# One layer of a graph network: VectorE scales the gathered rows ahead of the nodes' bias sum instead of behind it

**Profiler page.** One profiled execution on the slowest core, in us unless ns is written; L12 is line 12 of the kernel. 1 busy time (PEld: TensorE's weight loads), 2 busy tenths in 40 slices (PEclk: granted clock), 3 DMA queues, 4 the chain that ended last, 5 costly groups with the idle time before them and its releaser, 6 DMA issues.

```text
span 6520.1 us, 124499 instructions
## 1 busy us (share of the span) xinstructions
PE 4487.1 (69%) x24961; PEld 3159.8 (48%) x24961; DVE 4188.6 (64%) x11602; ACT 2384.5 (37%) x4915; POOL 4679.1 (72%) x4343
## 2 busy tenths in 40 slices
PE   9802776776888777776988855558888887886000
PEld 7602666665555444444655534444554555664000
DVE  9913998887444788785776659994444447997000
ACT  6501554554444211111221124435555554554000
POOL 6767776776766578776877777757776776665777
PEclk9956887877999888888999975559999998887555
DMA  8994776776777555556876659987776777886111
GB/s 129 132 54 112 211 211 187 207 206 187 216 216 217 116 81 85 78 81 112 157 147 132 132 133 268 266 253 204 210 206 195 211 210 209 246 246 199 46 46 41
DMA packets 1434339, 1075.07 MB, mean 165 GB/s; under 512 B 906210, under 2 KB 1087778, under 8 KB 1434236
## 3 DMA queue, kind: packets, MB, share of 16 engines
q1 hardware_dynamic: 1107820, 931.20, 49.7%
q0 software_dynamic: 225952, 141.24, 17.1%
q10 hardware_dynamic: 100464, 1.61, 2.7%
HBM read 710.83 MB, written 391.04 MB: 169 GB/s over the span
## 4 chain that ended last, share of the span: by engine, by line
POOL 22%; issue 12%; DMA 9%; DVE 7%; PE 2%; SPq 2%; DVEq 1%; POOLq 0%; ACT 0%; ACTq 0%
POOL stack L712 11%; DMA T<-summed,idx_sum 5%; POOL T L698 5%; POOL out_rows L679 4%; DVE nres L1501 2%; DVE key L1564 1%; DMA T<-res 1%; DMA T<-nres 1%; DMA FA<-res 1%; DVE res L1479 1%; DVE nres L1487 1%; POOL T L692 1%; DVE res L1473 1%; DVE nres L1551 1%; DVE nstat_var L1522 1%
## 5 line engine op out<-in xcount | busy, mean ns | idle before, releaser
L815 PE MATMUL bank<-eye,stack 128*128 128x128 f32 x2744 | 518.2, 321 | 936.1 <-DVE idx_src_own L1363 297.0
L1564 DVE TENSOR_TENSOR_SCAN key<-side,key,bank 64x512 f32<-64x512 f32 x686 | 870.5, 1269 | 272.7 <-PE bank L913 251.9
L712 POOL DMA_INDIRECT stack<-G,idx_src_own x784 | 758.2, 967 | 320.8 <-issue 260.0
L712 POOL DMA_INDIRECT stack<-T,idx_src_own x784 | 747.9, 954 | 295.0 <-issue 294.7
L815 PEld LDWEIGHTS bank<-eye,stack 128*128 128x128 f32 x2744 | 356.2, 163 | 1041.4 <-issue 1040.6
L941 PE MATMUL bank<-wide,brows 128*68 128x512 f32 (+5 forms) x1568 | 694.1, 593 | 0.2 <-ACT brows L1086 0.2
L1051 ACT ACTIVATE wide_n<-bank 128x512 f32<-128x512 f32 x686 | 412.0, 601 | 573.3 <-PE bank L825 560.7
L698 POOL DMA_INDIRECT V<-summed,idx_sum x294 | 475.0, 1616 | 194.6 <-issue 128.6
L698 POOL DMA_INDIRECT T<-summed,idx_sum x294 | 467.2, 1589 | 198.4 <-DMA T<-summed,idx_sum 101.7
L1043 ACT ACTIVATE key<-bank 64x512 f32<-64x512 f32 x686 | 406.2, 592 | 309.8 <-PE bank L815 291.7
L662 POOL DMA_INDIRECT wide_rows<-in_x,edge_i x392 | 391.7, 999 | 168.4 <-issue 114.0
(11 more groups left out here) (279 smaller groups left out, 10393.9 us busy)
## 6 DMA issues: line engine op xcount, KB each, us to landing
side<-same_d SPq DMA_DIRECT2D x784, 128.0 KB
T<-nres SPq DMA_DIRECT2D x294, 256.0 KB
nrows<-T SPq DMA_DIRECT2D x294, 256.0 KB
src_rows<-src_d SPq DMA_DIRECT2D x196, 256.0 KB
shared<-T SPq DMA_DIRECT2D x196, 256.0 KB
G<-nres SPq DMA_DIRECT2D x196, 256.0 KB
nrows<-G SPq DMA_DIRECT2D x196, 256.0 KB
T<-res SPq DMA_DIRECT2D x294, 128.0 KB
```

Of the source, the lines that this page charges most:

```text
L712: pool.indirect_dma_start(into[q][:, j, 0:w], None, table[p.fwd], bass.IndirectOffsetOnAxis(idx_all[p.fwd_idx][:, cols[j]], 0)).then_inc(g ...
L815: last = T.transpose(tile_of(bank[b][0:width, :], j), stack[q][:, j, 0:width], eye[:, :])
L1564: V.tensor_tensor_scan(key[b][0:D, :], side[q][:, :], a, key[1 - b][0:D, EG - 1:EG], p.agg[0], p.agg[1]).then_inc(s["agg_ready"].sem, 1)
```

**Old kernel.**

| what | before |
|---|---|
| time, median of 3 (lowest to highest) | 6517.67 us (6514.2 to 6518.33) |
| time of the profiled execution / its span | 6521.85 us / 6520.1 us |
| PE, DVE, ACT, POOL busy in the span | 69%, 64%, 37%, 72% |
| first and last start of `mrows` (L1459, one for each group of `l2a`) | 1622.8 us, 2161.0 us |
| `l2a` between 1700 and 2100 us: VectorE instructions that wait for L904, times | 71 |

**Reference program.**

```python
def _graphconv_left(x, s, d, n):
    deg = jnp.maximum(segment_sum(ones_like(s), s, n), 1.0)
    msg = (x / deg[:, None])[s]
    return segment_sum(msg, d, n)

def _sage_layer(x, s, d, n, W, b, use_activation):
    agg = _graphconv_left(x, s, d, n)
    h = concatenate([x, agg], axis=1) @ W + b
    return relu(h) if use_activation else h

x = _sage_layer(x, src, dst, n, W1, b1, True)     # the layer of this change
x = _sage_layer(x, dst, src, n, W2, b2, True)
x = _sage_layer(x, usrc, udst, n, W3, b3, False)
```

**Modification.** On VectorE in phase `l2a`, `receive` (group g+4) and `add_up_nodes` (group g+1) change places in the iteration. No instruction is added, removed or resized, no buffer and no wait changes.

```diff
                     elif p.hidden:
-                        order = [(a["scan"], scan), (a["post"], message_rows), (a["post"], add_up_nodes),
-                                 (a["receive"], receive)]
+                        order = [(a["scan"], scan), (a["post"], message_rows), (a["receive"], receive),
+                                 (a["post"], add_up_nodes)]
```

**Estimate beforehand.** With TensorE's wait for the scaling gone, GpSimd's gathers were to bound l2a: 0.56 to 0.61 us less a group over about 95 steady groups, 53 to 58 us, less a little for fill and drain, giving 6465 us, range 6455 to 6488.

**Outcome.** New time over old: 0.9913, so faster.

| what | before | after |
|---|---|---|
| time, median of 20 runs each (lowest to highest) | 6549.98 us (6514.2 to 6572.98) | 6474.75 us (6454.95 to 6532.32) |
| ratio of the times, 95% interval | | 0.9913 (0.9893 to 0.9933) |
| span of the profiled execution | 6520.1 us | 6462.5 us |
| bias sum of the nodes in this phase (L1487), first and last start | 1624.9, 2162.1 us | 1625.5, 2109.8 us |
| the same, over its 97 steps: one group | 5.54 us | 4.99 us |

The change makes the kernel faster by 0.7 to 1.1% (the quotient of the two medians alone would be 0.9885, which lies outside the interval). The three runs of before that were known first lie at the fast end of the twenty, so the time of before is 32 us higher here than in the table ahead of the prediction. Both times spread by 59 us and more from run to run; a difference of a few us can be read only inside one phase of a trace.

A forecast was written before the change was run, and what follows sets the result against it.

The forecast's parts named there:

- how the wait was made: VectorE, phase l2a: scaling stands behind the nodes' bias sum, which waits for L904's end; TensorE's transpose waits 0.64 us a group.
- one wait: TensorE, phase l2a: all idle time is the stack's transpose waiting for VectorE's scaling, 72 times, 46.1 us in 400.
- the next bound: GpSimd in l2a, running free: four gathers take 4.94 to 4.97 us, so a group takes 4.95 to 5.0.
- also starts earlier: VectorE in l2a: the scan behind the bias sum starts earlier too; no size given.
- where the scaling would run: VectorE's 1.55 us hole after mrows: scaling ends near 1909.7, a microsecond before L904, stack ready some 2.5 us sooner.
- TensorE's own need: TensorE in l2a: without the wait a group needs 4.91 us; with no idle time left it is busy 98%.
- clock and DMA: Phase l2a: granted clock might fall from 1.00 to 0.85; DMA share rises from 0.75 to about 0.84, perhaps costing some gain.
- The feared way to end slower: TensorE's clock granted 0.85: 4.91 us becomes 5.78 a group, or 6540 us; chance of slower by over 0.2%: 0.03.

**Why the prediction found the gain, and where it was wrong.**

**The main cause.** In the kernel before, TensorE waited 46.1 us in every 400 us of the phase, 0.64 us a group, for VectorE's scaling of the stack, which stood behind a bias sum that itself waited for TensorE. With the scaling ahead of that sum the wait was 0.3 us in 400, a group took 4.99 us instead of 5.54, and the phase 52.9 us less. The prediction named this wait, its cause and its size, and took 53 to 58 us off. Measured were 52.9 us in the phase, 57.6 us between the two spans, and 0.87% of the time in the timed runs (interval 0.67 to 1.07%, that is 44 to 70 us of 6549.98).

**Right: how the wait was made.** By the prediction TensorE's own work made VectorE's scaling late: the scaling stood behind the sum, and the sum needed the end of the nodes' last matmul (L904). In the trace the chain is L904's end, sum 0.69 us, gap 0.43, scaling 0.42, start of the transpose 0.35, against the node matmuls and transposes that TensorE still had (L864 and L825). With the old order and the scaling done one group further ahead, and with the scaling ahead of the sum but still held until L904 had ended, no wait of the transpose for the scaling was left.

**Wrong: that this wait was the only thing the order cost.** The prediction called TensorE's idle time "one wait" and took the next bound to be GpSimd once it was gone; it mentioned the scan behind the sum only in passing ("also starts earlier"). With the old order kept and the scaling merely done one group further ahead, TensorE's wait for the scaling was gone, but a group took 5.16 us, not 5.0: TensorE now waited 33.0 us in 400 ahead of L838, the edges' first matmul, for the scan. The old order makes two loops through VectorE, one through sum, scaling and transpose (5.54 us), a second through sum, scaling and scan (5.16 us on average where it was the one that held, 5.48 in the longest of four kinds of group). Putting the scaling ahead of the sum shortens both, since more of the scaling then runs before L904 ends and less between L904 and the scan. With the scaling ahead of the sum but held until L904 had ended, a group took 5.32 us and TensorE waited 44.3 us in 400 for the scan: the second loop gets shorter only where the scaling runs before L904 ends. Only the first loop can be seen as a wait in the kernel before. The second can be worked out from its timeline:

```profile
1912.20 1.27 DVE L1564 TENSOR_TENSOR_SCAN key<-side,key,bank 64x512 f32<-64x512 f32 x1
```

L904 started at 1909.54 and the scan ended at 1913.47; where a scan is waited for, L838 follows it by 0.15 us and the next L904 follows L838 by 0.98. Together that is 5.06 us, less than the first loop by 0.5 and more than GpSimd's 4.97. The same sum over four groups in a row of that trace (from 1881.83 on: 5.12, 5.06, 5.40 and 5.22 us) gives 5.20, an estimate of what the first cure alone leaves; 5.16 was measured. The forecast of 4.95 to 5.0 us a group came true because the change cures both, not because the one wait was all; that part is luck.

**Wrong: where the scaling would run.** The prediction placed it right behind mrows, to end a microsecond before L904 "so that it delays nothing", with the stack ready 2.5 us sooner. It did not run there. With the change it waited 110.5 us in 400 for gathered rows, 1.4 us a time. In one group of the trace it ended at 1906.44 when L904 had ended at 1905.94, and the sum started 0.42 us behind L904 where 0.03 to 0.16 is usual; only 26 of some 80 sums in those 400 us still waited for L904 (71 before). The prediction had seen that GpSimd would set the pace, but not that an engine which sets the pace keeps the step that takes its data waiting in each group, and, in an in-order list, all that stands behind it; in this trace that was the sum and the scan. About half of TensorE's remaining wait, 16.1 us in 400 ahead of L838, comes from this. The other half does not: with one gather of four left out, and no wait of the scaling for rows, 7.5 us in 380 stayed, 0.40 us in every fourth group, where the scan starts a third of a microsecond later behind the sum than in the others (0.79 us instead of 0.44 to 0.49). The kernel's loop holds four groups; that the turn of the loop makes the difference is not shown by a run of its own.

**Right: the next bound.** GpSimd's gathers were forecast to set it at 4.94 to 4.97 us a group, and the group took 4.99. With one gather of four left out, the changed kernel took 4.87 us a group and TensorE was busy 97% of the time; the kernel before, with the same gather left out, took 5.52 us and the ratio was 1.0002 (0.9983 to 1.0021). So the gathers bound the changed kernel and did not bound the one before; an earlier release of GpSimd's buffers was not what the change paid with. The Trainium skill, "DMA: Bandwidth & Descriptors", section "SWDGE vs HWDGE vs iDMA", says that for a DMA issued from GpSimd a program on its cores computes the descriptors. The traces agree with such a cost in the engine itself: one gather took 0.944 us of GpSimd and 0.30 us of issue gap, at a DMA share of 0.75 as of 0.83.

**Off in size: TensorE's own need.** The prediction took 4.91 us a group from TensorE's busy time, and so 98% busy after the change; it was 94.9%. With the changed kernel and three gathers of four, four groups in a row took 4.86, 4.88, 4.72 and 5.16 us with a wait of 0.40 in the last, which leaves 4.80 us a group. Busy spans of matmuls add up less where one follows the other at once: in one group of the changed kernel the node transposes ran until 1907.23 by their record, while the transpose of the stack started at 1907.07. The Trainium skill, "Perfetto Trace Analysis", section "Tensor Engine Instruction (MATMUL, LD_WEIGHTS)", says that the profiler's end of a matmul is computed and not seen; the overlap agrees. It cost the prediction nothing, since GpSimd's 4.97 us stood above both.

**Right: clock and DMA.** The clock stayed at 1.00 with TensorE 94.9% busy, and also at 96.9% with three gathers; the DMA share rose to 0.83 (forecast 0.84). The feared way to end slower did not occur.

**The absolute time.** The forecast of 6465 us was the median of the three first runs of before, 6517.67 us, less 52.7. Over twenty runs before is 6549.98 us and after 6474.75, a distance of 75 us between the medians, while the ratio of the comparison gives 57 us and the phase itself 53. The base was the wrong term of the sum: three runs within 4 us of each other said little about a kernel whose twenty runs spread by 59: their median lay 32 us under that of the twenty. By the ratio, 0.9913 of 6549.98 is 6493 us, beyond the 6455 to 6488 of the forecast; that the median of after, 6474.75, lies near 6465 is luck. It is the difference that the rows carried, not the time.

**What to carry to other kernels.**

On an engine that runs its steps in order, look for a step whose inputs are long there but which stands behind one that waits for another engine; if that other engine waits for it in turn, the pair is a loop, and moving the step forward can take the wait away. Then list all loops through that engine and their lengths, not only the one that shows as a wait: the second longest, and the rate of the engine that feeds them, say how much of the wait comes back. When two engines wait for the same instruction, take work away from one of them; if nothing moves, its wait was free.

**What the runs showed of the hardware that was not expected.**

- The same kernel varied more between two sets of runs than the change moved it: before had a median of 6549.98 us in one set of runs and 6485.19 in another. Within a phase the traces agree far better: without one of four gathers the kernel before took 5.52 us a group in the second set, against 5.54 with all four in the first.
- TensorE at 96.8 busy us of 100 kept its granted clock of 1.00 (2.4 GHz) in this one-core kernel; before the change it was at 88.5 with the same clock.
- In the kernel before the sum started 0.03 to 0.16 us behind the end of the TensorE work that it waited for (L904), by the records. Where the scaling was made to wait for the same work in its place, it started 0.21 to 0.34 us behind it; what made that longer is open.
- With the scaling ahead of the sum, the scan started 0.44 to 0.49 us behind the end of the sum in three groups of four and 0.79 us in the fourth, with all gathers as with three of four. The loop of that kernel holds four groups. With three gathers this left TensorE a wait of 0.40 us in every fourth group.
